# A 512-wide output product of a small attention, cut into two 256-wide halves at other places of the PE queue

## The edit

For layer 2 (two groups per chunk) and the steps below the last group, which are those of the chunks 0 and 1, the 512 output columns are computed in two products of 256. Outputs 0 to 255 come between the third and the fourth turned weights of the even step; outputs 256 to 511 come between the first and the second turned weights of the step after it. Chunks 2 and 3, and all of layer 1, keep the whole product at its old place.

```diff
-                def attention_out(a, at, name):
+                def attention_out(a, at, name, sides=(0, 1)):
+
                     s = small[a.layer]
                     loaded(pe, name)
                     pe.wait_ge(s["feat_done"], at + 1)
-                    mm = pe.matmul(xbank[0:SQ, :], feature(at), plain(name, at, 0, D), start=(at == 0), stop=(at == C - 1))
+                    if len(sides) == 2:
+                        mm = pe.matmul(xbank[0:SQ, :], feature(at), plain(name, at, 0, D), start=(at == 0),
+                                       stop=(at == C - 1))
+                    else:
+                        h, = sides
+                        pe.matmul(xbank[0:SQ, side(h)], feature(at), plain(name, at, h * D // 2, D // 2),
+                                  start=(at == 0 and h == 0), stop=False)
                     if at == C - 1:
                         mm.then_inc(sum_done, 1)
...
+                        by_halves = a.per == 2 and k < a.groups
                         if k - 1 < a.groups:
                             turn_weights(a, HG * (k - 1))
+                            if by_halves and a.ends(k - 4) is not None:
+                                attention_out(a, a.ends(k - 4), name, (1,))
                             turn_weights(a, HG * (k - 1) + 1)
...
                         if k - 1 < a.groups:
                             turn_weights(a, HG * (k - 1) + 2)
+                            if by_halves and a.ends(k - 3) is not None:
+                                attention_out(a, a.ends(k - 3), name, (0,))
                             turn_weights(a, HG * (k - 1) + 3)
-                        if a.ends(k - 3) is not None:
+                        if a.ends(k - 3) is not None and not by_halves:
                             attention_out(a, a.ends(k - 3), name)
```

## The program it belongs to

```python
def reference(x, ctx_2048, mask_BxS2_ik0, mask_Bx1xSxS2_ff0, ...):
    x = _L0_xattn_ref(x, ctx_2048, ctx_2048, ...)      # two attentions of 16 heads of 128, and an MLP
    x = _L1_xattn_ref(ctx_2048, x, mask_BxS2_ik0, ...) # latents: 16 heads of 32, and an MLP
    x = _L2_xattn_ref(x, ctx_2048, mask_Bx1xSxS2_ff0, ...)
    x = _L3_xattn_ref(x, ctx_2048, ...)                # one head of 512
    return x

# _L2_xattn_ref: 32 query heads of 16, 8 key/value heads
q = (hidden @ Wq + bq).reshape(b, l, KVH, GROUPS, HD).transpose(0, 2, 3, 1, 4)
k = (enc @ Wk + bk).reshape(b, s, KVH, HD).transpose(0, 2, 1, 3)
v = (enc @ Wv + bv).reshape(b, s, KVH, HD).transpose(0, 2, 1, 3)
scores = jnp.einsum('bkgld,bksd->bkgls', q, k) * scale + encoder_attention_mask[:, :, None, :, :]
attn = jax.nn.softmax(scores, axis=-1)
out = jnp.einsum('bkgls,bksd->bkgld', attn, v).transpose(0, 3, 1, 2, 4).reshape(b, l, H)
out = out @ Wo + bo
x = out + hidden_state          # then a layer norm
```

## Baseline

| What | Before |
|---|---|
| Time, median of 3 runs | 413.6 us (412.31 to 414.03) |
| The profiled execution's own time | 411.78 us |
| Its span on the slowest core | 409.9 us |
| Spans of the 8 cores | 408.0 to 409.9 us |
| Mean granted TensorE clock | 0.999 to 1.000 on every core |
| PE busy | 399.2 us (97%), 3269 matmuls |
| DVE, ACT, POOL busy | 258.0 us (63%), 235.9 us (58%), 83.4 us (20%) |
| Chain that ended last, by engine | PE 86%; DMA 8%; DVE 3%; issue 1%; ACT 1% |
| Output products L883, both small attentions | 16 matmuls of 512 columns, median 592 ns each |
| Turned weights L850 | 160 matmuls of 112 columns, median 257 and 259 ns |

### One profiled run, no edit

How to read it: one execution, slowest core, us unless ns; L and a number is a source line. 1 busy time by engine, 2 the same in 40 slices (tenths; PEclk the granted TensorE clock), 3 DMA queues, 4 the chain that set the end, 5 groups by cost and what they waited for, 6 DMA issues and landing times.

```text
span 409.9 us, 8814 instructions; the slowest of 8 cores (408.0 to 409.9 us)
## 1 busy us (share of the span) xinstructions
PE 399.2 (97%) x3269; PEld 343.8 (84%) x3269; DVE 258.0 (63%) x573; ACT 235.9 (58%) x568; POOL 83.4 (20%) x137
## 2 busy tenths in 40 slices
PE   8889999999999999999999999999999999999997
PEld 7778999999998889988989988987866978766695
DVE  3667676575677656665756665574695675688532
ACT  4565574564576364755554753673686765698610
POOL 1512342331334023332413232000100400100000
DMA  8899997754453252463343335279850489700000
GB/s 191 217 295 255 245 323 272 173 192 129 163 194 122 90 181 78 157 198 135 87 146 130 106 111 197 86 256 268 303 197 2 140 301 282 274 2 2 2 2 24
DMA packets 15718, 66.86 MB, mean 163 GB/s; under 512 B 1766, under 2 KB 3014, under 8 KB 9404
## 3 DMA queue, kind: packets, MB, share of 16 engines
q1 hardware_dynamic: 11230, 58.32, 44.9%
q10 hardware_dynamic: 4446, 7.97, 6.6%
HBM read 66.04 MB, written 0.25 MB: 162 GB/s over the span
## 4 chain that ended last, share of the span: by engine, by line
PE 86%; DMA 8%; DVE 3%; issue 1%; ACT 1%; SPq 0%; ACTq 0%
PE bank_proj L267 11%; PE bank_proj L269 11%; PE bank_proj L268 11%; DMA raw<-in_block 8%; PE bank_proj L693 6%; PE bank_o L723 5%; PE bank_o L276 4%; PE bank_s L276 4%; PE bank_x L267 4%; PE bank_x L268 4%; PE bank_x L269 4%; PE bank_t L710 2%; PE bank_o L874 2%; PE bank_proj L833 2%; PE bank_s L850 2%; PE bank_x L883 2%
## 5 line engine op out<-in xcount | busy, mean ns | idle before, releaser
L1297 DVE TENSOR_TENSOR piece_low<-raw,piece_high 128x512 fp32r<-128x512 f32 x100 | 70.9, 731 | 14.2 <-ACT piece_high L1023 14.2
L1715 POOL TENSOR_SCALAR p<-p,rinv 112x376 f32<-112x376 f32 x32 | 39.3, 1227 | 159.4 <-DVE rinv L1404 159.4
L1023 ACT CAST piece_high<-raw 128x512 fp32r<-128x512 f32 x100 | 59.8, 620 | 9.0 <-DMA raw<-in_block 6.7
L267 PE MATMUL bank_proj<-ctxT_high,piece_high 128*128 128x376 f32 (+1 forms) x144 | 49.0, 341 | 0.5 <-DVE piece_low L1297 0.2
L268 PE MATMUL bank_proj<-ctxT_low,piece_high 128*128 128x376 f32 (+1 forms) x144 | 48.3, 335 | 0.0
L269 PE MATMUL bank_proj<-ctxT_high,piece_low 128*128 128x376 f32 (+1 forms) x144 | 48.2, 335 | 0.0
L267 PE MATMUL bank_proj<-vblock_high,ctxT_high 128*126 128x512 f32 x108 | 43.3, 401 | 2.6 <-DVE vblock_low L1297 2.4
L269 PE MATMUL bank_proj<-vblock_high,ctxT_low 128*126 128x512 f32 x108 | 42.7, 395 | 0.0
L268 PE MATMUL bank_proj<-vblock_low,ctxT_high 128*126 128x512 f32 x108 | 42.5, 393 | 0.0
L1063 ACT ACTIVATE kT_high<-bank_proj,cols 128x375 fp32r<-128x375 f32 x32 | 18.3, 573 | 40.5 <-PE bank_proj L269 40.5
L1297 DVE TENSOR_TENSOR vblock_low<-raw,vblock_high 128x512 fp32r<-128x512 f32 x38 | 31.1, 826 | 13.8 <-ACT vblock_high L1023 13.8
(11 more groups left out here) (255 smaller groups left out, 856.4 us busy)
## 6 DMA issues: line engine op xcount, KB each, us to landing
raw<-in_block SPq DMA_DIRECT2D x32, 1024.0 KB, 6.6
qraw<-in_qw ACTq DMA_DIRECT2D x29, 256.0 KB, 4.2
raw<-in_m0up SPq DMA_DIRECT2D x4, 1024.0 KB, 5.6
raw<-in_m1up SPq DMA_DIRECT2D x4, 1024.0 KB, 8.3
raw<-in_block SPq DMA_DIRECT2D x8, 256.0 KB, 4.8
row<-in_rows SPq DMA_DIRECT2D x8, 224.0 KB, 11.9
raw<-in_l1q SPq DMA_DIRECT2D x1, 1024.0 KB, 9.5
raw<-in_l1kl SPq DMA_DIRECT2D x1, 1024.0 KB, 7.0
```

What stands on the lines that cost most here:

```text
L267: pe.matmul(out, sh, mh, start=first, stop=False)
L1023: nc.scalar.copy(split_piece(u)[0], raw_piece(u)).then_inc(w_high, 1)
L1297: nc.vector.tensor_tensor(low, raw_piece(u), high, ALU.subtract).then_inc(w_split, 1)
L1715: nc.gpsimd.tensor_scalar(p[:, n % 2, 0:SKB], p[:, n % 2, 0:SKB], rinv[:, n % 2:n % 2 + 1], None, ALU.mult).then_inc(p_normed, 1)
```

## Measured

Change in run time: -0.48%.

| | Before | After |
|---|---|---|
| Device time, median of 10 runs each | 412.69 us | 410.62 us |
| Ratio, 95% interval | | 0.9952 (0.9928 to 0.9975) |
| Profiled execution, its span on the slowest core | 411.78 us, 409.9 us (core 7) | 410.64 us, 408.8 us (core 2) |
| Spans of the 8 cores | 408.0 to 409.9 us | 406.5 to 408.8 us |
| Mean granted TensorE clock | 0.999 to 1.000 | 0.999 to 1.000 |

The kernel became about 2 us or 0.5% faster in this comparison. Slow runs of 442 to 464 us, in which the cores of a die ran at a lower clock wherever the clock is on record (one of these ten of the kernel before, and two each of the kernel before, of the first half alone and of the second half alone in the experiments), are left out of every ratio and mean and of the medians of the experiments; without the one of 449.74 us, the 412.69 us are 412.52 us.

A forecast was written before the change was run, and what follows sets the result against it. The prediction took TensorE to bound layer 2's attention. Stalls of 0.59 us per chunk less 0.1 us gave about 0.5 us, at most 1.0 us, taken as 0.9 us: 412.7 us, range 411.6 to 414.2 us.

The forecast's parts named there:

- Two stalls per chunk: Layer 2's attention on TensorE: waits of 0.3 us in the even step and 0.29 us in the odd, both filled.
- A charge of 0.1 us per chunk: Chunks 0 and 1: starting a second product costs an estimated 0.1 us, leaving about 0.5 us gain per chunk.
- A cut from 1.0 to 0.9 us: Chunks 0 and 1 together: gain 1.0 us at most, taken as 0.9 us since ScalarE keeps next to no slack.
- The way to the slower side: Layer 2: delayed turns make ScalarE's copy and exponentials slip; four slips of 0.2 us leave 414.2 us.
- the 0.2 us that the prediction gave it: A half of about 0.5 us overhangs its stall on TensorE and delays the turn behind it by 0.2 us.
- the base that the gain was taken from: Whole kernel's time before the change, 413.6 us in 3 runs, from which the 0.9 us gain was subtracted.

The follow-up runs named there:

- the first half alone: Against the kernel before, only outputs 0 to 255 moved into the even step's stall, outputs 256 to 511 at the old place: 411.65 us, ratio 0.9978.
- the second half alone: Against the kernel before, only outputs 256 to 511 moved into the odd step's stall, outputs 0 to 255 at the old place: 412.34 us, ratio 0.9986.

## Afterwards

### Why the prediction was right in its mechanism and missed the time

The main cause of the measured gain is that four standstills of TensorE in layer 2, two for each of the first two chunks of 128 features, now have half an output product in them. In each, the next turn (a transposition on TensorE) waited until ScalarE had emptied the bank that it writes. The stage in which they lie, from the layer's first turned softmax scales to its last output product on TensorE, takes 21.02 us on every core against 22.24 us before, within 0.02 us. That is 1.22 us of the 2.07 us between the two medians. With the same two halves one after the other at the old place it takes 22.26 us. Behind the stage nothing changed on the slowest cores: it is 25.90 us from the last output product to the end before, and 25.86 us after.

- **Two stalls per chunk, ended by ScalarE's copies out of the two banks that the turned weights and scales alternate between: right.** The prediction read them as 0.3 and 0.29 us, 0.59 us for a chunk. With only the first half moved the two chunks took 0.60 us less, with only the second half moved 0.68 us less, with both 1.22 to 1.24 us less. The second stall is a little longer than it was read: the prediction let a turn hold the queue for 0.31 us there too, and without a stall the next product starts after 0.28 us (368.71 to 368.99 us). The Trainium skill's page "Perfetto Trace Analysis", section "Optimization Strategy", says that the same gap repeating on the engine that should be saturated can mean too little SBUF or PSUM for the next tile. This trace agrees as far as the releaser goes: the turn behind each gap started right after ScalarE's copy out of the bank that it needed (366.98 and 367.13 us, 369.71 and 369.86 us). More banks were not tried.
- **A charge of 0.1 us per chunk for starting a second product: mis-sized.** With the two halves one after the other at the old place the stage was 0.02 us longer for both chunks, 0.01 us per cut. To the start of the next turn a half held the queue for 0.44 us (the prediction said about 0.5 us), and the whole product, put between the same two turns, for 0.86 us. By the Trainium skill, "TensorE: Matmul & The Clock Gate", section "Step-by-step: what each phase is for", the drain of one matmul overlaps the fill of the next, and weight loads are pulled ahead of running matmuls; these numbers agree, as a stream of products pays nothing visible for being cut.
- **A cut from 1.0 to 0.9 us because ScalarE had next to no slack: mis-sized.** It was idle for 0.69 and 0.68 us ahead of the two copies of the softmax scales that come forward. The first half alone left 0.40 us of that, the second alone 0.26 us, both left no idle time on record. Still the copy started 0.35 us behind the start of the turned scales before and after (369.11 to 369.46 us, 368.56 to 368.91 us), so it was not late. The slack was just enough, and the stage gained 1.22 us and not 0.9 us. VectorE, which the prediction left out, went from 0.86 to 0.15 us of idle time ahead of the maximum over the next scores, so it had little more to give.
- **The way to the slower side, later turns making the exponentials slip, did not come.** Each half moved the turn behind it by less than the 0.2 us that the prediction gave it: by 0.16 us in the first stall (0.78 us from turn to turn after, 0.62 us before) and 0.12 us in the second (0.72 and 0.60 us). Even the whole product in the first stall of each chunk, which lasts 0.86 us from its start to that of the next turn, gave the full 0.59 us of the two stalls that it fills (stage 21.65 us). The prediction's sum for this way is wrong too: four slips of 0.2 us are 0.8 us, which takes 413.6 - 0.9 us to 413.5 us and not to 414.2 us.
- **The step that failed most is the base that the gain was taken from.** The prediction said 412.7 us, 411.6 to 414.2 us, from 413.6 us in 3 runs, which lay 0.9 us above the same kernel's median of 10 runs, 412.69 us. Of the miss of 412.7 - 410.62 = 2.08 us, this is 0.91 us, the stage's gain is 1.22 - 0.9 = 0.32 us, and 0.85 us remain. (Against 412.52 us, the median without its one run of 449.74 us, the base is 1.08 us and 0.68 us remain.) Neither term is enough by itself: moved down by 0.91 us the range would begin at 410.7 us, still above the 410.62 us, and by both at 410.4 us. The width of the range came from the spread of single runs, and its lower end lay only 1.1 us below the forecast.
- **Of those 0.85 us only a part can be an effect.** Timed again in another comparison the changed kernel and the one before took 411.28 and 413.08 us, ratio 0.9964 (0.9946 to 0.9982). The stage's 1.22 us would be a ratio of 0.9970, which lies in both intervals. The mean over all cores and runs, steadier than the slowest core of each run, fell from 409.23 to 407.85 us, by 1.38 us. Whether the changed program reaches the stage earlier was tested: with both halves at the old place this mean was 409.27 us, no earlier. Whether 0.1 or 0.2 us of the change lies outside the stage stays open, as each mean is uncertain by about 0.1 us.

### What to carry to other kernels

When the bounding engine stalls at fixed places of its queue for a bank that another engine empties, read the stall from start-to-start distances (the records overlap, and none of these stalls showed as idle time), and put independent work there that stands elsewhere in the same queue. The work need not fit: with 0.44 and 0.86 us put into a stall of 0.3 us the full 0.3 us came back each time. Check first that all engines which feed it have as much slack as is to be won, here 0.69 us on ScalarE and 0.86 us on VectorE for 0.6 us, and take the base for a gain of 0.3% from more than three runs: here three were 0.9 us off.

### What the runs showed of the hardware that was not expected

The slowest core of a run often owes its place to the first 40 us or so, which the change does not touch: in six of the seven profiled runs the slowest core was also the last to reach layer 2's stage, and in each of the six it was already the last of the eight after 200 matmul records (42.0 to 44.7 us). In the profiled run with only the second half moved, core 3 took 411.2 us and the other seven 407.5 to 409.0 us. The timeline of PE on core 3 shows the longest of its waits:

```profile
26.76 0.47 PE L267 MATMUL bank_proj<-vblock_high,ctxT_high 128*126 128x512 f32 x1 [1.66 <-DVE vblock_low L1310]
```

The busy times by stretch of the same core (PE, PEld, DVE, ACT, POOL, then the granted clock, DMA share and GB/s):

```profile
24.00:26.00 2.00, 1.10 (x7) 0.66 (x5) 0.35 (x2) 0.73 (x2) 0.00 (x0) 1.00 0.99 296
26.00:28.00 2.00, 1.24 (x4) 1.04 (x5) 2.00 (x5) 1.69 (x4) 0.00 (x0) 0.78 1.03 252
28.00:30.00 2.00, 2.00 (x7) 1.51 (x6) 1.27 (x4) 0.85 (x3) 0.00 (x0) 0.50 1.24 306
30.00:31.00 1.00, 1.00 (x5) 0.81 (x4) 0.66 (x2) 1.00 (x3) 0.88 (x1) 0.73 0.78 217
31.00:32.00 1.00, 1.00 (x7) 0.95 (x6) 1.00 (x3) 0.89 (x2) 1.00 (x3) 1.00 0.73 182
```

The waits of that core from 23 to 28 us lead back to a load:

```profile
DVE vblock_low L1310 <- ACT vblock_high L1036: 1.7, 1, 1.7
...
ACT vblock_high L1036 <- DMA raw<-in_block: 1.4, 1, 1.4
```

TensorE stood still for 1.66 us while the DMA engines were fully busy (share 0.99 to 1.03). Then the granted clock fell from 2.4 to 1.2 GHz (0.50) and came back within the stretch from 30 to 31 us. Over the 32 compared runs of the kernel before, the 10 core spans with a mean granted clock of 0.997 or less were 411.8 us on average, the 238 with 0.9985 or more 409.1 us; whether a late load stands ahead of each of them is not shown. So a late load and the lower clock behind it can move the device time more than the change under study, and a difference of 1 us has to be read from the stage, where it is the same on all cores to 0.03 us.
